# Convolutional window attention on eight cores: values projected ahead of the first product, and one output matmul a chunk in place of three

## The diff under test

The values (weights `wvt`, with bias) are now computed for the whole image in seven f32 matmuls ahead of the first product, in the place of the 16 `spin_raw` matmuls, whose results nobody reads. ScalarE writes them, scaled by a power of two out of a bound on their size, to a padded image `vp`, from which the strips are copied. `windows` then transposes 96 rows of values, and of each group of sums a head needs its own 32 rows alone: three scaled copies in place of one. `project` is one matmul with the transposed output weights. The three products that made `ph` are left out, and two strip copies stand later in the order; the strip buffers are four in place of five, so one more strip is copied by GpSimd in the attention stretch.

```diff
-STRIPS = 5
-PREP_SLOTS = ((0, 1), (0, 2), (0, 3), (0, 4), (1, 1), (1, 2), (1, 3), (1, 4), (2, 0), (2, 1), (2, 2))
+STRIPS = 4
+PREP_SLOTS = ((0, 1), (0, 2), (1, 1), (1, 2), (1, 3), (1, 4), (2, 0), (2, 1))
...
-    out = [("taps_dve",), ("raw", 0, 0), ("raw", 0, 1), ("taps_first",), ...
+    out = [("taps_dve",), ("v_abs",), ("raw", 0, 0), ("raw", 0, 1), ("v_bound",), ("taps_first",), ...
-           ("xfp", 0), ("xfp", 1), ("xfp", 2), ("largest",), ("xfp", 3), ("scales",)]
-    out += [("w", ZERO), ("spin_raw", 16), ("qk", 0, 0), ("low", ZERO), ("comb", HALF)]
+           ("xfp", 0), ("xfp", 1), ("xfp", 2), ("largest",), ("xfp", 3), ("scales",), ("v_scale",)]
+    out += [("w", ZERO)] + [("values", t) for t in range(NCH)] + [("qk", 0, 0)] + [("v_out", t) for t in range(NCH)]
+    out += [("low", ZERO), ("comb", HALF)]
...
-            (0, 5): [("strip", 2)], (0, 6): [("strip", 3)],
-            (2, 6): [("strip", 4)]}
+            (2, 4): [("strip", 2)],
+            (2, 6): [("strip", 3)]}
...
+            def v_bound():
+                e.wait_ge(vabs_ok, 1)
+                e.wait_ge(sc_ok, 1)
+                e.matmul(gn_ps[0:C, 16:17], sv_abs, mhalf[0:CA, 0:1], start=True, stop=True).then_inc(vsum_mm, 1)
+
+            def values(t):
+                if t == 0:
+                    e.wait_ge(wqk_ok, 3)
+                    e.wait_ge(wv_ok, 1)
+                    e.wait_ge(const_ok, N_CONST_QK)
+                elif t == 2:
+                    e.wait_ge(z_ok2, 2)
+                    e.wait_ge(vs_ok, 1)
+                elif t >= 3:
+                    e.wait_ge(values_ok, t - 2)
+                e.wait_ge(xn_ok, 2)
+                e.matmul(values_ps[t % 3][0:C, 0:CP], wvt[:, :],
+                         xp_v[:, PAD + t * CP // W:PAD + (t + 1) * CP // W, PAD:PAD + W],
+                         start=True, stop=True).then_inc(values_mm, 1)
...
# windows: TensorE transposes, ScalarE and VectorE copy, 96 columns in place of 97
-                    last = e.transpose(win_ps[q % 3][0:NQ, b * CA:(b + 1) * CA],
-                                       strip_buf[t % STRIPS][:, o:o + NQ], ident[0:CA, 0:CA])
+                    last = e.transpose(win_ps[q % 3][0:NQ, b * C:(b + 1) * C],
+                                       strip_buf[t % STRIPS][0:C, o:o + NQ], ident[0:C, 0:C])
...
# project, TensorE
-                zv = z_sb[:, t % 2, :].rearrange("p (b n) -> p b n", b=CB)
-                for h in range(NH):
-                    last = e.matmul(proj_ps[0:C, 0:CP], ph[:, h, :], zv[:, :, h * T * T:(h + 1) * T * T],
-                                    start=(h == 0), stop=(h == NH - 1))
-                last.then_inc(proj_ok, 1)
+                e.matmul(proj_ps[0:C, 0:CP], wpt[:, :], z_sb[:, t % 2, :], start=True, stop=True).then_inc(proj_ok, 1)
...
# ScalarE
+            def v_out(t):
+                e.wait_ge(values_mm, t + 1)
+                if t == 0:
+                    e.wait_ge(vs_ok, 3)
+                r0, r1 = PAD + t * CP // W, PAD + (t + 1) * CP // W
+                scaled(vp_v[:, r0:r1, PAD:PAD + W], values_ps[t % 3][0:C, 0:CP].rearrange("p (r c) -> p r c", c=W),
+                       sc[0:C, v_scale:v_scale + 1]).then_inc(values_ok, 1)
+
+            e.wait_ge(wqk_pe, 3)
+            copy(wvt[0:C, :], PS[4][0:C, 0:C]).then_inc(wv_ok, 1)
...
# value_sum, ScalarE
-                n0, n1 = (4 * NH * T * T * b for b in ZSUB[sub])
-                copy(z_sb[:, t % 2, n0:n1], z_ps[zg % 2][0:CA, 0:n1 - n0]).then_inc(z_ok, 1)
+                q0, q1 = ZSUB[sub]
+                for h in range(NH):
+                    rows = slice(h * HD, (h + 1) * HD)
+                    src = z_ps[zg % 2][rows, 0:4 * (q1 - q0) * NH * T * T].rearrange("p (b h n) -> p h b n", h=NH, n=T * T)
+                    dst = z_sb[rows, t % 2, 4 * q0 * T * T:4 * q1 * T * T].rearrange("p (b n) -> p b n", n=T * T)
+                    last = scaled(dst, src[:, h], sc[rows, v_back:v_back + 1])
+                last.then_inc(z_ok, 1)
...
# VectorE
+            def v_abs():
+                e.wait_ge(wv_ok, 1)
+                e.scalar_tensor_tensor(sv_abs, wvt[:, :], -1.0, wvt[:, :], ALU.mult, ALU.max).then_inc(vabs_ok, 1)
...
+            def v_scales():      # four operations on one column
```

More of the change, by code:

```diff
@@ L80 @@
 ZSUB = [(0, 2), (2, 4), (4, 6), (6, 7)]
-STRIPS = 5
-PREP = (0, 1, 8, 9, 10, 2, 3, 4, 5, 6, 7)
-PREP_SLOTS = ((0, 1), (0, 2), (0, 3), (0, 4), (1, 1), (1, 2), (1, 3), (1, 4), (2, 0), (2, 1), (2, 2))
+STRIPS = 4
+PREP_SLOTS = ((0, 1), (0, 2), (1, 1), (1, 2), (1, 3), (1, 4), (2, 0), (2, 1))
+NPREP = len(PREP_SLOTS)
 WPART, WFREE = 112, NO * KH * NO // 112
@@ L93 @@
 CHAIN = 4
-NW = 16
+NW = 14
 AV = (("value_sum", 0, 0), ("windows", 0, 2), ("windows", 0, 3), ("project", 1), ("tok_split", 2),
@@ L100 @@
       ("value_sum", 0, 3), ("windows", -1, 1), ("gram", 2))
-ONCE = {0: [("soft_max", UNITS - 2)], 1: [("soft_exp", UNITS - 2)], 2: [("probs", UNITS - 2)],
-        3: [("soft_max", UNITS - 1)], 4: [("soft_exp", UNITS - 1)], 6: [("probs", UNITS - 1), ("strip", 5)],
-        8: [("strip", 6)]}
+ONCE = {0: [("soft_max", UNITS - 2)], 1: [("soft_exp", UNITS - 2), ("strip", 4)], 2: [("probs", UNITS - 2)],
+        3: [("soft_max", UNITS - 1)], 4: [("soft_exp", UNITS - 1)], 6: [("probs", UNITS - 1)], 7: [("strip", 5)],
+        9: [("strip", 6)]}
 SLOT = (("ln2_n", 1), ("warm", 2), ("attn", 0), ("hidden", 2, 0), ("warm", 2), ("ln2", 0), ("hidden", 2, 1),
@@ L208, in build @@
         tok_t_ps = PS[5]
+        values_ps = (PS[6], PS[7], PS[5])
         token_ps, attn_ps, warm_ps = (PS[3], PS[0]), (PS[6], PS[6]), PS[7]
@@ L215, in build @@
         xp = sb("xp", [CA, HP * WP])
-        ws = sb("ws", [128, 1576])
+        vp = sb("vp", [C, HP * WP])
         lg = sb("lg", [2 * NO, T, MN])
@@ L228, in build @@
         wqk = sb("wqk", [CA, NH, 2 * HD])
-        wv = sb("wv", [C, CA])
+        wvt = sb("wvt", [CA, C])
         wpt = sb("wpt", [C, C])
-        ph = sb("ph", [CA, NH, C])
         bo = sb("bo", [2 * NO, NH]); bdm = sb("bdm", [2 * NO, 1])
@@ L248, in build @@
         ones = sb("ones", [128, 128])
-        sc = sb("sc", [128, 12])
+        sc = sb("sc", [128, 16])
         gk = sb("gk", [128, NP]); wsc = sb("wsc", [128, NP])
         wmax = sb("wmax", [WPART, 1])
-        strips = [sb(f"strip{t}", [CA, NB1 * SR * QW]) for t in range(STRIPS - 1)]
+        strips = [sb(f"strip{t}", [128, NB1 * SR * QW]) for t in range(STRIPS - 1)]
+        ws = strips[STRIPS - 2]
         with ExitStack() as conv_ctx:
@@ L263, in build @@
         vl = sb("vl", [NQ, VR, 4, 128], F16)
-        strips.append(sb("strip4", [CA, NB1 * SR * QW]))
+        strips.append(sb("strip3", [CA, NB1 * SR * QW]))
         assert 2 * VR * 4 * 128 * 2 + NB1 * SR * QW * 4 <= (6 + 4 + 2) * PN * 4
-        z_sb = sb("z_sb", [CA, 2, CB * NH * T * T])
+        z_sb = sb("z_sb", [C, 2, CB * T * T])
         zx = sb("zx", [128, N])
@@ L275, in build @@
         h8 = sb("h8", [128, 2, FF, CP], F8)
-        strip_buf = [t[:, :] for t in strips]
+        strip_buf = [t[0:CA, :] for t in strips]
         s0, s1 = strip_buf[0], strip_buf[1]
@@ L307, in build @@
         s_abs = ev[0:CA, 0, 0:NH * KH]
+        sv_abs = ev[0:CA, 0, NH * KH:NH * KH + C]
         s_flat = pl[:, :, :].rearrange("p k n -> p (k n)")[0:WPART, TWO * PN:TWO * PN + WFREE]
@@ L314, in build @@
         z_rest, z_sq, z_inv, z_scale, z_pow, lg_scale, lg_back = range(3, 10)
+        v_sum, v_pow, v_scale, v_back = range(10, 14)
         names = """
+         wv_ok vabs_ok vsum_mm vs_ok values_mm values_ok
          abs_ok sum_mm sc_ok wmax_ok wmax_mm z_ok2 wsc_ok w_flat_in back_ok x_in0 x_in1 x_in2 x_in3 w_dm_in w_qk_in w_in const_ok dm_pad_ok wqk_pe wqk_ok wt_pe wch_ok wcl_ok tap_ok tapd_ok ring_ok comb_ok
@@ L327, in build @@
         S = {n: ctx.enter_context(nc.semaphore(n)) for n in names.split()}
[L328 removed]
+        (wv_ok, vabs_ok, vsum_mm, vs_ok, values_mm, values_ok,
+         abs_ok, sum_mm, sc_ok, wmax_ok, wmax_mm, z_ok2, wsc_ok, w_flat_in, back_ok, x_in0, x_in1, x_in2, x_in3, w_dm_in, w_qk_in, w_in, const_ok, dm_pad_ok, wqk_pe, wqk_ok, wt_pe, wch_ok, wcl_ok, tap_ok, tapd_ok, ring_ok, comb_ok,
          quant_ok, quant_ok2, prep_pe, prep_ok, bias_ok,
@@ L339, in build @@
         out_ok, x_in = (out_ok0, out_ok1), (x_in0, x_in1, x_in2, x_in3)
-        N_CONST_GN, N_CONST_QK, N_CONST, N_WIN, N_ALL = 3, 17, 25, 27, 30
+        N_CONST_GN, N_CONST_QK, N_CONST, N_WIN, N_ALL = 3, 17, 26, 28, 31
         xp_v = xp[:, :].rearrange("p (r c) -> p r c", c=WP)
+        vp_v = vp[:, :].rearrange("p (r c) -> p r c", c=WP)
         x1_high = x1[:, 0:512].bitcast(BF16).rearrange("p (n two) -> p n two", two=2)[:, :, 1]
@@ L429, in win_v @@
         def win_v(q):
-            return win_ps[q % 3][0:NQ, 0:4 * CA].rearrange("p (b c) -> p b c", c=CA)
+            return win_ps[q % 3][0:NQ, 0:4 * C].rearrange("p (b c) -> p b c", c=C)
         def strip_wait(e, t):
@@ L436, in strip_src @@
         def strip_src(t):
```

(63 more changed lines are left out.)

4 lines of the change are left out of this document (1 added, 3 removed).

## What the kernel has to compute

```python
def _L0_conv_ref(x, w_qkv, b_qkv, w_dm, b_dm, bias_table, w_proj, b_proj):   # C = 96, 3 heads, 7 x 7 windows
    qkv = jnp.einsum('oc,bchw->bohw', w_qkv, x) + b_qkv[None, :, None, None]
    ...
    attn = conv_general_dilated(qk, w_dm, ...) + b_dm[None, :, None, None]    # 7 x 7, 64 -> 49 channels a head
    attn = jax.nn.softmax(attn + bias_table..., axis=2)                       # over the 49 taps
    v_pad = jnp.pad(v, ((0, 0), (0, 0), (0, 0), (PAD, PAD), (PAD, PAD)))
    vw = jnp.stack([v_pad[..., i // WIN:i // WIN + H, i % WIN:i % WIN + W] for i in range(WIN * WIN)], axis=3)
    out = jnp.sum(vw * attn[:, :, None], axis=3).reshape(B, C, H, W)
    return jnp.einsum('oc,bchw->bohw', w_proj, out) + b_proj[None, :, None, None]

x = x + _L0_conv_ref(_gn(x), ...)          # x is (8, 96, 56, 56) f32
t = _to_tokens(x)
t = t + _L1_attn_ref(_ln_t(t), ...)        # attention without softmax, 6 heads
t = t + _L1_ffn_ref(_ln_t(t), ...)         # feed-forward layer in rounded formats
x = _from_tokens(t, x)
```

## Where the time went without the edit

| what | value |
|---|---|
| time, median of 3 runs | 295.77 us (295.37 to 296.21) |
| span of the profiled execution, slowest core | 292.8 us |
| spans of the 8 cores in it | 290.8 to 292.8 us |
| busy over the span: TensorE, VectorE, ScalarE, GpSimd | 253.8, 209.3, 132.5, 70.2 us |
| granted clock from 20 to 30 us, and from 30 to 40 us | 0.59, 0.90 |
| a steady attention chunk, 215.01 to 223.07 us: TensorE, VectorE, ScalarE, GpSimd busy | 8.06, 6.22, 5.50, 2.16 us |
| granted clock in that chunk | 1.00 |

### Profiler output for the unedited kernel

One profiled execution on the slowest core, in us unless ns is written; L12 is line 12 of the kernel. 1 busy time (PEld: TensorE's weight loads), 2 busy tenths in 40 slices (PEclk: granted clock), 3 DMA queues, 4 the chain that ended last, 5 costly groups with the idle time before them and its releaser, 6 DMA issues.

```text
span 292.8 us, 5487 instructions; the slowest of 8 cores (290.8 to 292.8 us)
## 1 busy us (share of the span) xinstructions
PE 253.8 (87%) x2103; PEld 170.3 (58%) x2103; DVE 209.3 (71%) x469; ACT 132.5 (45%) x256; POOL 70.2 (24%) x102
## 2 busy tenths in 40 slices
PE   1977969899999599998799896989999998899982
PEld 0324546555666255775576475677888855467641
DVE  2686699954989768878688866567777852368762
ACT  0068133654661525232316345466666632058882
POOL 8602000211311111220204011023222242044642
PEclk9995888999999899999799997588999999999999
DMA  6830000000000000000000000000000000000112
GB/s 164 197 59 2 0 1 0 2 0 2 1 0 0 2 1 1 2 0 0 2 0 0 0 2 2 1 3 2 2 2 2 3 2 0 0 1 26 34 45 64
DMA packets 3681, 4.62 MB, mean 16 GB/s; under 512 B 2246, under 2 KB 3303, under 8 KB 3607
## 3 DMA queue, kind: packets, MB, share of 16 engines
q1 hardware_dynamic: 3656, 4.27, 5.9%
HBM read 3.07 MB, written 1.20 MB: 15 GB/s over the span
## 4 chain that ended last, share of the span: by engine, by line
PE 53%; DVE 28%; ACT 7%; issue 6%; POOL 2%; DMA 2%; POOLq 0%; DVEq 0%; ACTq 0%
PE bank L694 11%; PE bank L766 6%; PE bank L795 6%; PE bank L606 6%; PE bank L784 5%; PE bank L841 3%; DVE pl L1167 3%; DVE al L1304 2%; DVE exw L1295 2%; PE bank L846 2%; DMA x<-in_x 2%; DVE rx L1167 2%; PE bank L655 2%; DVE mx L1278 2%; PE bank L673 2%
## 5 line engine op out<-in xcount | busy, mean ns | idle before, releaser
L694 PE MATMUL bank<-qkh,wch 128*98 128x419 f16 x156 | 55.7, 357 | 0.1
L694 PE MATMUL bank<-qkl,wch 128*98 128x419 f16 x156 | 55.4, 355 | 0.0
L694 PE MATMUL bank<-qkh,wcl 128*98 128x419 f16 x156 | 55.1, 353 | 0.0
L573 POOL TENSOR_TENSOR qkl<-pl,qkh 128x465 f16<-128x465 f32 x18 | 19.5, 1085 | 108.4 <-ACT qkh L888 108.4
L1309 DVE TENSOR_TENSOR vl<-bank,vh 100x388 f16<-100x388 f32 x49 | 25.2, 557 | 11.5 <-ACT vh L888 11.3
L606 PE MATMUL bank<-x 96*128 96x512 bf16 x73 | 23.1, 470 | 6.6 <-DMA x<-in_x 6.6
L694 PEld LDWEIGHTS bank<-qkh,wch 128*98 128x98 f16 x156 | 20.2, 130 | 12.1 <-issue 3.1
L985 ACT ACTIVATE ex<-ex,sc 98x392 f32<-98x392 f32 x12 | 7.5, 623 | 40.3 <-DVE ex L1281 40.3
L694 PEld LDWEIGHTS bank<-qkh,wcl 128*98 128x98 f16 x156 | 20.2, 129 | 9.3
L841 PE MATMUL bank<-w1t 96*128 96x384 bf16 x116 | 25.1, 326 | 0.0
L694 PEld LDWEIGHTS bank<-qkl,wch 128*98 128x98 f16 x156 | 20.1, 129 | 7.8
(11 more groups left out here) (200 smaller groups left out, 528.5 us busy)
## 6 DMA issues: line engine op xcount, KB each, us to landing
out<-xo SPq DMA_DIRECT2D x7, 168.0 KB, 2.1
ah<-in_L_conv_w_dm SPq DMA_DIRECT2D x1, 600.2 KB
pl<-in_L_conv_w_dm SPq DMA_DIRECT2D x1, 600.2 KB, 12.7
x<-in_x SPq DMA_DIRECT2D x1, 504.0 KB, 5.7
x<-in_x SPq DMA_DIRECT2D x1, 336.0 KB, 6.3
x<-in_x SPq DMA_DIRECT2D x2, 168.0 KB, 7.0
ws<-in_L_ffn_W SPq DMA_DIRECT2D x2, 144.0 KB
ws<-in_L_conv_w_qkv SPq DMA_DIRECT2D x1, 108.0 KB
```

Of the source, the lines that this page charges most:

```text
L573: e.tensor_tensor(qkl[:, k, :], pl[:, k, :], qkh[:, k, :], ALU.subtract).then_inc(qk_lo, 1)
L694: last = e.matmul(conv_bank(gg), wt[:, weight(k, part), y * 2 * NO:(y + 1) * 2 * NO], rhs, start=(part == 0 and y == 0 and term == 0), sto ...
```

## A guess before measuring

TensorE, ScalarE and VectorE, with 6.2 to 6.8 us of work each, were to bound the attention chunks at about 7.05 us. Minus 7.5, plus 2, minus 0.5 gave minus 6 us: 289.8 us, range 286.0 to 294.0 us.

## On the chip

The edit cost 5.5% of the run time.

The kernel takes 312.06 us (311.06 to 313.09) against 295.77 us: a ratio of 1.0551, with a 95% interval of 1.0526 to 1.0576. It became 16.3 us slower, where 6 us faster was forecast.

The account below looks back on a forecast made before the run.

Parts of the forecast that it names:

- The step that failed: Attention chunks: three engines with 6.2 to 6.8 us of work and short buffer rings give a period of about 7.05 us.
- The small copies: ScalarE in the attention chunks: three copies of about 0.26 us each, partly overlapped, add 0.8 to 1.3 us a chunk.
- The product takes a third: TensorE's output product in each chunk: one matmul in place of three takes about 0.75 us, 1.5 us less work.
- The front: Ahead of the first product: seven value matmuls replace sixteen warming ones and start it about 2 us later.
- The three preparation steps: Preparation: three fewer steps return about 0.5 us.
- The strongest way to the other side: Small copies bind attention chunks near 7.7 us, value matmuls delay first product 5+ us: about 297 us; chance of slower 0.07.

## Looking back

### Why the prediction was wrong

The main cause: each group of sums went out in three scaled ScalarE copies of 32 partitions in place of one copy, and ScalarE, with a wait for VectorE that it had in every chunk already, became what sets the period of the attention stretch. Its work in a steady chunk rose from 5.50 to 7.99 us, and the chunk from 8.06 to 10.17 us. With one copy a group, the output product as short as in the change and the values still projected ahead, a steady chunk took 7.75 us, and the kernel 295.6 to 300.6 us instead of 312.06. With one copy a group and three output products it was 8.03 us and 304.60 us; the 8.9 us that remain lie ahead of the steady chunks, in the front and the first two chunks. With the three copies kept and TensorE filled with matmuls at its higher clock the chunk stayed at 10.17 us.

The forecast was a sum of three terms: 7.5 us less in the attention chunks, 2 us more ahead of the first product of the convolution, and 0.5 us less for three preparation steps that were left out. On the slowest cores the stretch from the first to the last output product became 10.1 us longer, the first product of the convolution started 3.3 us later, and the third term did not show.

- **The step that failed: the period was taken from the busy times of the engines.** Three engines with 6.2 to 6.8 us of work were to give a period of about 7.05 us. But ScalarE's list has a point in every chunk where it waits 1.94 us for VectorE, which must first split three quads and normalise the tokens. That wait did not shrink: it was 1.94 us before as well, hidden under TensorE's 8.06 us. Busy time plus this wait plus 0.2 us is the period with three scaled copies (10.17 us) and with three plain ones beside three products (8.76 us). With three plain copies ScalarE's work was 6.64 us, inside the forecast, and its round, from one copy of the tokens to the next, was at the higher clock 8.76 us with three products and 8.77 us with one: longer than the 8.06 us of before. So this step alone would have turned the gain of the chunks into a loss.
- **The small copies: mis-sized too.** The prediction took 0.26 us each, partly overlapped, and 0.8 to 1.3 us more work in a chunk. They took 357 ns for 128 elements and 305 ns for 64; three of them in a row took 1.08 us, so nothing overlapped, and the work rose by 2.49 us. Of the 357 ns some 92 are the scale read from a column: without it the same copy took 265 ns, which is what had been forecast. The kernel before already showed it in scaled and unscaled copies of like size (588 ns for the 128x392 weight copies, 486 ns for a 98x392 one). The Trainium skill, ScalarE: Activation LUTs, section What ACT_TABLE_LOAD costs, gives 186 ns plus 0.833 ns an element with scale and bias as immediates, about 93 ns more for each operand read as a column, and an overlap of about 93 ns between activations that follow one another. The traces agree with the 93 ns of the column operand; the overlap was not there for these copies.
- **The product takes a third: right in size, and worth little.** The forecast was 0.75 us in place of 2.26, 1.5 us less work, and 1.0 us less in each chunk. At the higher clock the product was busy for 0.92 us where it had been for 2.42. With one copy a group, one product gave 7.75 us and three products 8.03: the 1.5 us were worth 0.3 us, as the loop through ScalarE and VectorE stood next in line.
- **The clock was left out of the chunks.** In the change TensorE waits in a chunk, 0.86 us for VectorE's residual and 0.51 us for the copies, and its granted clock was 0.50 from 231.01 to 234.42 us:

```profile
228.20 0.54 PE L825 MATMUL bank<-ident,x 96*112 96x96 f32 x4 [0.86 <-DVE x L1379]
229.25 0.18 PE L812 MATMUL bank<-ah,vh 100*128 100x48 f16 x1 [0.51 <-ACT z_sb L915]
...
231.01:234.42 3.41, 3.41 (x47) 3.40 (x46) 1.74 (x9) 3.29 (x10) 1.26 (x2) 0.50 0.00 0
```

This cost the steady chunks of the slowest core nothing more, as ScalarE was as slow: on another core ScalarE's round took 10.17 us at a clock of 0.83 and at 1.00. On two cores two rounds at 0.68 took 10.66 us. It is a second limit close behind: with plain copies alone the chunk stayed at 10.05 us at 0.83, and the kernel at 310.95 us; with three products beside them it was 8.76 us at 1.00, and 307.35 us.

- **The front: right in direction, its size too low on the slowest core.** Two us later was forecast for the first product of the convolution. It started 3.3 us later on the slowest core, and 2.1 us later by the median of the eight cores (33.93 against 31.79 us), so by the median the forecast was near. On the slowest core the value matmuls began 1.9 us later than the warming ones (`spin_raw`) had, and took 7.93 us where those took 6.46. Ahead of them the projections, matmuls with the query and key weights, ran at a little over half the rate; the first line is of before, the second of the change:

```profile
L673 PE MATMUL bank<-xp,wqk 97*64 97x496 f32 x12 | 2.7, 584 | 0.1
...
L704 PE MATMUL bank<-xp,wqk 97*64 97x496 f32 x12 | 5.5, 1052 | 0.0
```

In the profiled executions this was so, wholly or in part, on two of the eight cores before and on seven in the change; no run shows why. In the kernel with one copy and three products, taking the value matmuls out gave 2.8 us back, and taking out the bound on the values gave nothing.

- **The three preparation steps: nothing came back that shows.** From the first product of the convolution to the first output product the slowest core took 153.58 us before and 155.44 us in the change, some 1.9 us more where 0.5 us less was forecast. No run takes this apart.
- **The strongest way to the other side**, the prediction's own case for a slower kernel, named the right engine and the right direction, but put the chunks near 7.7 us and the time at 297 us.

One part stays open. With one copy, three products and the warming matmuls back, the kernel still took 301.81 us, a ratio of 1.0183 (1.0116 to 1.0249) to before. On the slowest core of its profiled execution the first two chunks took 15.94 and 10.00 us at granted clocks of 0.50 and 0.80, against 11.88 and 8.67 us before. Why the clock stayed low longer there is not shown; the later strip copies, the four strip buffers and the bound on the values were still in that kernel.

### What to carry to other kernels

A period is not the largest busy time: follow each engine through its list once, add the waits that stand in it whatever the others do, and only then ask what more instructions on it cost. Splitting one copy into three small ones over fewer partitions saved nothing here: two thirds of the elements went away from each copy, and 487 ns became 3 x 357. The plain copies of 32 partitions, 214 ns for 64 elements and 265 ns for 128, give about 0.8 ns an element and a fixed part of some 160 ns (an estimate from these two), which is paid once for each copy. A scale that is a power of two can be multiplied into the weights once, and a loop that an edit leaves waiting is to be timed at both clocks, since a gain on one engine can be lost to another's clock.

### What the runs showed of the hardware that was not expected

- Copies of 32 partitions and 128 elements, one after another from one bank, did not overlap: three scaled ones took 1.08 us at 357 ns each, three plain ones 0.81 us at 265 ns. Copies of 100 partitions and 384 elements did: three of 489 ns took 1.25 us. Which of the two sizes makes the difference was not tried.
- Waits of 0.86, 0.51 and 0.20 us within a chunk of 10.17 us went with a granted clock of 0.50 for about 3.4 us of it. The same chunk with three products in place of one, with TensorE waits of at most 0.6 us, stayed at 1.00, and so did the chunk with one copy and one product, where TensorE waited once, 0.6 us.
- Adding 1.5 us of matmuls without use to a chunk made it 1.3 us shorter, as the clock stayed at 1.00 (10.05 to 8.76 us, plain copies).
